# Query and key projections in one PSUM bank, and the row thresholds scaled on ScalarE

## The edit

q and k of a unit are projected into the two halves of one `ps_g` bank, as one use of it, and ScalarE copies both with one instruction into a joint tile. The scaling that makes `thr_bias` moves from VectorE to ScalarE, where it stands ahead of the penalties. The last round of MAX8 signals a semaphore of its own, `found_done`, which ScalarE and GpSimd wait for; VectorE no longer waits for the last MAX8 nor scales.

```diff
--- before.py
+++ after.py
@@ -60,16 +60,16 @@
 
 
 
-G_ORDER = [("q", 0), ("k", 0), ("v", 0, 0),
-           ("q", 1), ("k", 1), ("v", 0, 1),
-           ("q", 2), ("k", 2), ("tx", 0), ("tx", 1),
-           ("q", 3), ("k", 3), ("v", 1, 0),
-           ("q", 4), ("k", 4), ("v", 1, 1),
-           ("q", 5), ("k", 5), ("tc", 0), ("tc", 1), ("ft",), ("q", 6), ("k", 6),
+G_ORDER = [("qk", 0), ("v", 0, 0),
+           ("qk", 1), ("v", 0, 1),
+           ("qk", 2), ("tx", 0), ("tx", 1),
+           ("qk", 3), ("v", 1, 0),
+           ("qk", 4), ("v", 1, 1),
+           ("qk", 5), ("tc", 0), ("tc", 1), ("ft",), ("qk", 6),
            ("fm", 0), ("fm", 1),
-           ("q", 7), ("k", 7)]
+           ("qk", 7)]
 G_PER_IT = len(G_ORDER)
-G_BEFORE = 2 * TT + 2
+G_BEFORE = 2 * TT + 1
 PEELED = 2
 
 
@@ -96,7 +96,7 @@
         return has_batch(it, -2)
     if name[0] in ("tx", "tc"):
         return has_batch(it, 1)
-    if name[0] in ("q", "k"):
+    if name[0] == "qk":
         return has_unit(it, name[1] + 1)
     return has_batch(it, 0)
 
@@ -147,8 +147,9 @@
         xt_hi, xt_lo = sb("xt_hi", [P, EC, T], F32R), sb("xt_lo", [P, EC, T], F32R)
         ct_hi, ct_lo = sb("ct_hi", [P, EC, T], F32R), sb("ct_lo", [P, EC, T], F32R)
 
-        q_pair = sb("q_pair", [P, 2, T])
-        k_pair = sb("k_pair", [P, 2, T])
+
+        qk_pair = sb("qk_pair", [P, 2, 2 * T])
+        q_pair, k_pair = qk_pair[:, :, 0:T], qk_pair[:, :, T:2 * T]
         v_half = sb("v_half", [P, 2, TT, E])
         scores = sb("scores", [P, 2, S_LEN])
         rest = sb("rest", [P, S_LEN])
@@ -207,7 +208,7 @@
         scores_done, scores_copied = sem("scores_done"), sem("scores_copied")
         thr_done, penalty_done, kept_done = sem("thr_done"), sem("penalty_done"), sem("kept_done")
         exp_done, inv_done, prob_done = sem("exp_done"), sem("inv_done"), sem("prob_done")
-        max_done = sem("max_done")
+        max_done, found_done = sem("max_done"), sem("found_done")
         turned, turned_copied = sem("turned"), sem("turned_copied")
         av_done, head_copied, proj_done = sem("av_done"), sem("head_copied"), sem("proj_done")
         head_split, head_high = sem("head_split"), sem("head_high")
@@ -346,28 +347,27 @@
                 pe.wait_ge(g_free, g_count(it, name) - 2)
                 return ps_g[g_bank(it, first_bank[0], name)]
 
-            def project(bank, w, xs_hi, xs_lo, pair):
+            def project(bank, w, xs_hi, xs_lo, pair, at=0):
 
                 for c in range(EC):
                     cols = slice(pair * P, (pair + 1) * P)
                     for n, (a, b) in enumerate(((w_hi[w], xs_hi), (w_hi[w], xs_lo), (w_lo[w], xs_hi))):
-                        last = nc.tensor.matmul(bank[:, 0:T], a[:, c, cols], b[:, c, :],
+                        last = nc.tensor.matmul(bank[:, at:at + T], a[:, c, cols], b[:, c, :],
                                                 start=(c == 0 and n == 0), stop=(c == EC - 1 and n == 2))
                 return last
 
             def project_qk(it, p):
 
                 nxt = (p + 1) % PAIRS
-                bank = general(it, ("q", p))
+                bank = general(it, ("qk", p))
                 if static(it) and it == 0 and nxt % 2 == 0 and nxt > 0:
                     pe.wait_ge(w_split, W_CHUNKS.index(("k", nxt // 2)) + 1)
                 if nxt == 0:
                     pe.wait_ge(x_split, it + 2)
-                project(bank, "q", xt_hi, xt_lo, nxt).then_inc(g_full, 1)
-                bank = general(it, ("k", p))
+                project(bank, "q", xt_hi, xt_lo, nxt)
                 if nxt == 0:
                     pe.wait_ge(c_split, it + 2)
-                project(bank, "k", ct_hi, ct_lo, nxt).then_inc(g_full, 1)
+                project(bank, "k", ct_hi, ct_lo, nxt, T).then_inc(g_full, 1)
 
             def project_v(it, half, chunk):
 
@@ -402,7 +402,7 @@
 
                 u = PAIRS * it + p
                 if not has_unit(it, p + 1) or p == 0:
-                    pe.wait_ge(g_free, g_before(it) if p == 0 else g_count(it, ("k", p - 1)))
+                    pe.wait_ge(g_free, g_before(it) if p == 0 else g_count(it, ("qk", p - 1)))
                 if has_unit(it, p - 1):
                     pe.wait_ge(scores_copied, 2 * u)
                 pe.sem_inc(pe_passed, 1)
@@ -511,11 +511,10 @@
             pe.wait_ge(g_free, 2 * TT - 1)
             pe.wait_ge(x_split, 1)
             pe.wait_ge(w_split, 1)
-            project(ps_g[0], "q", xt_hi, xt_lo, 0).then_inc(g_full, 1)
-            pe.wait_ge(g_free, 2 * TT)
+            project(ps_g[0], "q", xt_hi, xt_lo, 0)
             pe.wait_ge(c_split, 1)
             pe.wait_ge(w_split, 2)
-            project(ps_g[1], "k", ct_hi, ct_lo, 0).then_inc(g_full, 1)
+            project(ps_g[0], "k", ct_hi, ct_lo, 0, T).then_inc(g_full, 1)
 
             def body(it, parity):
                 first_bank[0] = g_first(it, parity)
@@ -580,8 +579,7 @@
                 u = PAIRS * it + p
                 if has_unit(it, p - 1):
                     act.wait_ge(scores_done, 2 * u)
-                empty(it, ("q", p), copy_to(q_pair[:, (p + 1) % 2, :]), slice(0, T))
-                empty(it, ("k", p), copy_to(k_pair[:, (p + 1) % 2, :]), slice(0, T))
+                empty(it, ("qk", p), copy_to(qk_pair[:, (p + 1) % 2, :]))
 
             def copy_scores(it, p):
                 u = PAIRS * it + p
@@ -599,6 +597,8 @@
                 b = (p - lag) % 2
                 if has_unit(it, p - lag - 2):
                     act.wait_ge(turned, 2 * (u - 1))
+                act.wait_ge(found_done, 4 * u + 4)
+                nc.scalar.activation(thr_bias[:, b, :], top[:, b, :, K_TOP - 1], ACT.Copy, scale=BIG).then_inc(thr_done, 1)
                 act.wait_ge(thr_done, u + 1)
                 for j in TILES:
                     nc.scalar.activation(prob[:, b, P_AT[j]:P_AT[j] + WIDTH[j]], scores[:, b, S_AT[j]:S_AT[j] + WIDTH[j]],
@@ -673,9 +673,7 @@
             nc.scalar.activation(gate_t[:], gates[:], ACT.Tanh).then_inc(gates_done, 1)
             act.wait_ge(consts_done, N_CONSTS)
             act.wait_ge(g_full, 2 * TT + 1)
-            copy_to(q_pair[:, 0, :])(ps_g[0][:, 0:T])
-            act.wait_ge(g_full, 2 * TT + 2)
-            copy_to(k_pair[:, 0, :])(ps_g[1][:, 0:T])
+            copy_to(qk_pair[:, 0, :])(ps_g[0][:])
             act.wait_ge(scales_done, 2)
 
             def empty_tokens(it, kind, t, dst):
@@ -790,16 +788,18 @@
                             dve.sem_inc(vec_passed, 1)
                         if r > 0:
                             dve.wait_ge(vec_steps, found[j])
-                        found[j] = step(nc.vector.max(top[:, b, j, 8 * r:8 * r + 8],
-                                                      tile(scores, b, j) if r == 0 else tile(rest, None, j)))
+                        ins = nc.vector.max(top[:, b, j, 8 * r:8 * r + 8],
+                                            tile(scores, b, j) if r == 0 else tile(rest, None, j))
+                        if r < ROUNDS - 1:
+                            found[j] = step(ins)
+                        else:
+                            ins.then_inc(found_done, 1)
                     if r < ROUNDS - 1:
                         for j in TILES:
                             dve.wait_ge(vec_steps, found[j])
                             found[j] = step(nc.vector.match_replace(
                                 tile(rest, None, j), top[:, b, j, 8 * r:8 * r + 8],
                                 tile(scores, b, j) if r == 0 else tile(rest, None, j), REMOVED))
-                dve.wait_ge(vec_steps, steps[0])
-                nc.vector.tensor_scalar(thr_bias[:, b, :], top[:, b, :, K_TOP - 1], BIG, None, ALU.mult).then_inc(thr_done, 1)
 
             def statistics(which, src, done):
 
@@ -943,7 +943,7 @@
 
                 u = PAIRS * it + p - lag
                 b = (p - lag) % 2
-                pool.wait_ge(thr_done, u + 1)
+                pool.wait_ge(found_done, 4 * u + 4)
                 pool.sem_inc(pool_passed, 1)
                 nc.gpsimd.tensor_scalar(max_bias[:, b, :], top[:, b, :, 0], -SCALE, 1.0, ALU.mult, ALU.mult
                                         ).then_inc(max_done, 1)
```

## What the kernel has to compute

```python
def attention(index, memory, Wq, Wk, Wv, W_proj, b_proj):
    q = einsum('bte,hed->bhtd', index, Wq)
    k = einsum('bse,hed->bhsd', memory, Wk)
    v = einsum('bse,hed->bhsd', memory, Wv)
    scores = where(causal, einsum('bhtd,bhsd->bhts', q, k) * HEAD ** -0.5, -inf)
    k_top = max(1, int(0.1 * s))                       # 25
    thresh = top_k(scores, k_top)[0][..., -1:]
    att = softmax(where(scores >= thresh, scores, -inf))
    return (att @ v).transpose(0, 2, 1, 3).reshape(b, t, N_HEAD * HEAD) @ W_proj + b_proj

x = x + tanh(g_xattn[0]) * attention(layernorm(x), ctx_1024, ...)
x = x + tanh(g_ffn[0]) * ffn(layernorm(x))             # bf16, rounded to fp8, one 512 x 512 matmul
```

## The kernel as it stood

| | |
|---|---|
| median of 3 runs | 2468.09 us (2465.7 to 2472.57) |
| the profiled execution, its own time | 2474.7 us |
| its span in the profile | 2472.2 us |
| mean granted TensorE clock | 0.979 |
| TensorE matmul busy | 2267.7 us (92%) |
| VectorE busy | 2223.4 us (90%) |
| GpSimd busy | 1777.6 us (72%) |
| ScalarE busy | 1749.3 us (71%) |

### Its profile

One profiled execution on the slowest core, in us unless ns is written; L12 is line 12 of the kernel. 1 busy time (PEld: TensorE's weight loads), 2 busy tenths in 40 slices (PEclk: granted clock), 3 DMA queues, 4 the chain that ended last, 5 costly groups with the idle time before them and its releaser, 6 DMA issues.

```text
span 2472.2 us, 69132 instructions
## 1 busy us (share of the span) xinstructions
PE 2267.7 (92%) x19968; PEld 1935.4 (78%) x19968; DVE 2223.4 (90%) x11307; ACT 1749.3 (71%) x5558; POOL 1777.6 (72%) x2767
## 2 busy tenths in 40 slices
PE   6879999999999999999999999999999999999994
PEld 5768878788787888778788787887878888788882
DVE  6998999989899999999989898999989989899994
ACT  5756777776677776777767777776767767777773
POOL 4656777767677777777767677777777767677776
PEclk8989999999999999999999999999999999999997
DMA  4221222222222222222222222222222222222222
GB/s 144 99 99 52 95 89 95 70 95 85 90 81 93 78 95 79 95 79 95 78 87 86 96 78 89 85 88 86 95 79 87 86 87 86 88 87 86 79 72 75
DMA packets 80978, 215.72 MB, mean 87 GB/s; under 512 B 7088, under 2 KB 13872, under 8 KB 80560
## 3 DMA queue, kind: packets, MB, share of 16 engines
q10 hardware_dynamic: 35712, 130.04, 15.9%
q1 hardware_dynamic: 44848, 80.62, 9.7%
HBM read 189.66 MB, written 20.97 MB: 85 GB/s over the span
## 4 chain that ended last, share of the span: by engine, by line
PE 45%; DVE 28%; ACT 10%; issue 9%; POOL 7%; ACTq 1%; DMA 0%; DVEq 0%; POOLq 0%; another core or an unknown queue 0%; SPq 0%
PE ps_g L354 18%; DVE rest L798 12%; DVE top L793 12%; PE ps_g L380 10%; PE ps_y L480 5%; PE ps_x L459 4%; PE ps_s L415 3%; POOL prob L966 2%; PE ps_t L436 2%; POOL prob L921 1%; ACT prob L615 1%; ACT prob L604 1%; DVE bn L807 1%; DVE res L896 1%; POOL ct_lo L940 1%
## 5 line engine op out<-in xcount | busy, mean ns | idle before, releaser
L793 DVE MAX8 top<-rest 128x8 f32<-128x256 f32 (+3 forms) x3072 | 759.4, 309 | 0.0
L921 POOL TENSOR_SCALAR prob<-prob,row_inv 128x256 f32<-128x256 f32 (+3 forms) x1024 | 411.5, 421 | 480.1 <-DVE row_inv L776 475.3
L798 DVE MATCH_REPLACE8 rest<-top,rest 128x256 f32<-128x256 f32 (+3 forms) x2048 | 609.8, 308 | 0.0
L615 ACT ACTIVATE prob<-prob,max_bias 128x256 f32<-128x256 f32 (+3 forms) x1024 | 428.4, 428 | 216.7 <-POOL prob L966 216.5
L966 POOL TENSOR_TENSOR prob<-scores,prob 128x320 f32<-128x320 f32 x512 | 438.9, 878 | 80.3 <-ACT prob L604 80.2
L793 DVE MAX8 top<-scores 128x8 f32<-128x256 f32 (+3 forms) x1024 | 258.8, 312 | 155.5 <-ACT scores L592 152.7
L480 PE MATMUL ps_y<-w_out,head_hi 128*128 128x512 f32 x1024 | 382.3, 414 | 5.9 <-DVE res L875 3.9
L354 PE MATMUL ps_g<-xt_hi,wq_hi 128*128 128x256 f32 x1024 | 305.6, 298 | 83.4 <-ACT dense L689 34.3
L604 ACT ACTIVATE prob<-scores,thr_bias 128x256 f32<-128x256 f32 (+3 forms) x1024 | 357.1, 431 | 9.1 <-DVE thr_bias L802 9.1
L354 PE MATMUL ps_g<-ct_hi,wk_hi 128*128 128x256 f32 x1024 | 298.9, 292 | 53.1 <-ACT v_half L567 30.0
L798 DVE MATCH_REPLACE8 rest<-top,scores 128x256 f32<-128x256 f32 (+3 forms) x1024 | 304.7, 308 | 0.0
(11 more groups left out here) (107 smaller groups left out, 5809.8 us busy)
## 6 DMA issues: line engine op xcount, KB each, us to landing
w_out<-w_out_kept ACTq DMA_DIRECT2D x248, 512.0 KB, 3.3
x_in<-in_x SPq DMA_DIRECT2D x32, 512.0 KB, 4.1
x_in<-in_ctx SPq DMA_DIRECT2D x32, 512.0 KB, 4.2
res<-in_x SPq DMA_DIRECT2D x32, 512.0 KB, 3.3
out<-res SPq DMA_DIRECT2D x32, 512.0 KB, 2.9
w_out_kept<-w_out SPq DMA_DIRECT2D x8, 512.0 KB, 3.8
w_out_raw<-in_L_xattn_W_proj SPq DMA_DIRECT2D x8, 256.0 KB, 4.7
res<-in_L_xattn_Wq SPq DMA_DIRECT2D x3, 512.0 KB, 6.6
```

Source lines behind the costliest of these rows:

```text
L615: nc.scalar.activation(at, at, ACT.Exp, bias=max_bias[:, b, j:j + 1], scale=SCALE, accum_out=row_sum[:, b, j:j + 1]).then_inc(exp_done, 1)
L793: found[j] = step(nc.vector.max(top[:, b, j, 8 * r:8 * r + 8], tile(scores, b, j) if r == 0 else tile(rest, None, j)))
L798: found[j] = step(nc.vector.match_replace(tile(rest, None, j), top[:, b, j, 8 * r:8 * r + 8], tile(scores, b, j) if r == 0 else tile(rest, ...
L921: return nc.gpsimd.tensor_scalar(out_, in_, a, b, ALU.mult, ALU.mult)
```

## Measured

New time over old: 0.9975, so close to no change.

| | before | after |
|---|---|---|
| median of 12 runs | 2469.69 us (2465.7 to 2475.94) | 2463.6 us (2459.17 to 2467.87) |
| ratio, 95% interval | | 0.9975 (0.9964 to 0.9985) |
| span of the profiled execution | 2472.2 us | 2462.4 us |
| mean granted TensorE clock | 0.979 | 0.982 |
| TensorE matmul busy | 2267.7 us | 2253.2 us |

The changed kernel is faster by 0.25%, about 6 us, where 0.8% had been forecast. Of the 14.5 us by which TensorE's busy time falls in the table, 7.5 us are 31 matmuls of the dense layer that the later trace lacks (256 records and 64.2 us before, 225 and 56.7 us after).

What follows compares the result with a forecast made beforehand. No single engine was taken to bound the kernel; the last chain lay 45% on TensorE, 28% on VectorE. VectorE's gain and 5 us for the bank, against 6 us for later penalties, summed to 20 us less: 2448 us, range 2418 to 2476.

Steps and rivals of the forecast that it cites:

- VectorE gains 12 to 33 us: Threshold scaling between two searches: 0.17 to 0.26 us a unit off VectorE, counted only where VectorE holds the chain.
- One bank for q and k is worth 5 us: Turns of the two shared banks: one bank eases TensorE's waits for v and dense copies, 5 us counted.
- On ScalarE the joint copy and the scaling cancel: ScalarE's total stays even: one 512-column copy saves about 0.18 us, the scaling adds some 0.2 us ahead of the penalties.
- The later penalties cost about 6 us in a few chains per batch: Penalties on ScalarE start about 0.2 us later in a few chains per batch: about 6 us lost.
- The strongest way to the other side: Later penalties delay GpSimd's subtraction and low parts of x and ctx: 0.6 us a batch, 19 us, nothing gained on VectorE.

## Looking back

### Why the prediction was right in its direction and wrong in its size

The prediction was 2448 us, 20 us less than the 2468.09 us that it started from; measured were 2463.6 us against 2469.69 us before, 6 us less (ratio 0.9975, 0.9964 to 0.9985). The direction held, and the time lies within the stated range, 2418 to 2476 us, but the size was three times too large. That the direction held is in part luck: VectorE's gain of 24 us and the 5 us that had been put for the bank would have been used up by the 29 us lost on ScalarE, had the bank not given more.

The main cause: the scaling of the thresholds costs 29 us on ScalarE, where the prediction had put 6. With the instruction left out and a constant in its place the changed kernel took 0.9858 of the time before, and with the instruction back, writing to a tile that nobody reads, 0.9975 again. What it costs depends on where it stands: left out beside three of the eight head pairs of a batch (p = 2, 5, 6) and kept beside the other five, the kernel took 0.9882. So three places in a batch cost 23 us, about 0.24 us each time (23 us / 96), nearly the whole 0.25 us by which the instruction moves what follows it. The other five cost 6 us together, no more than the uncertainty of that difference.

The traces show the same place by place. The table has the time in us from the start of a unit's score matmuls on TensorE to the start of the next unit's, as a mean over 25 batches, the fifth to the twenty-ninth, of one profiled execution of each kernel. The units p = 0, 3 and 4 take 9.42 or 9.43 us in all of them.

| | p = 1 | p = 2 | p = 5 | p = 6 |
|---|---|---|---|---|
| the kernel before | 10.29 | 8.05 | 8.54 | 5.65 |
| two banks, the scaling taken off VectorE and put nowhere | 9.81 | 8.05 | 8.53 | 5.65 |
| one bank, the scaling on VectorE | 9.84 | 8.05 | 8.54 | 5.87 |
| one bank, no scaling | 9.48 | 8.05 | 8.53 | 5.87 |
| the changed kernel | 9.43 | 8.28 | 8.78 | 6.10 |

So the change gains at p = 1 and loses at p = 2, 5 and 6, and the scaling on ScalarE is what loses there, but for 0.22 us at p = 6 that come with the bank. Over 32 batches these four places come out nearly even, a loss of 2 us, so that what is left of the gain in these executions lies at p = 7. That unit is left out of the table: the loop takes two batches at a turn, and in every second batch TensorE stands at p = 7 for 1.8 to 3.7 us before, and 1.7 to 2.8 us after, with nothing visible to wait for. Why these stops differ is open.

Step by step:

- *VectorE gains 12 to 33 us, since it holds the chain in part of the units only.* Right in size, and only in part for the reason given. With the scaling taken off VectorE and put nowhere, a constant in place of the thresholds and the same semaphore after the last MAX8 as in the change, the kernel took 0.9903 of the time before (0.9883 to 0.9923), 24 us less. With q and k in one bank the same step is 16 us (0.9924 to 0.9858). The prediction expected the gain in the lighter units, without a value projection beside them, where it took VectorE's search for the slower part. The table has none of it at p = 2, 5 and 6; it stands at p = 1, beside a value projection, where TensorE's wait for v halves (30.0 to 15.8 us in all), and at p = 7, in the batches where the loop turns (15.8 us on average before, 15.0 in this run, against 11.7 us in both kernels in the other batches). That the size came out is therefore luck in part. VectorE's wait for scores grew by 61 us in this run, which at first sight looks as if nothing were gained; a first explanation made that error and fell.
- *One bank for q and k is worth 5 us.* Undersized. Alone it is 19 us (ratio 0.9924, 0.9909 to 0.9940). TensorE's wait for v ahead of the k projection, 30.0 us before in 21 waits, is gone. The prediction had taken it as hidden behind other waits, and that holds only in part: the wait for prob_t grew from 5.1 to 29.7 us. By the table the bank alone takes 0.45 us a batch off p = 1 and adds 0.22 us at p = 6, which makes 7 us of the 19; the rest is seen at p = 7 and not explained. With VectorE relieved, the bank is worth 11 us (0.9903 to 0.9858), and with the scaling on ScalarE only 2 us (0.9982 to 0.9975).
- *On ScalarE the joint copy and the scaling cancel.* This is the step that failed, and with it the size of the next term. In busy time the balance is nearly even: copies of q and k 190.7 us before and 150.2 us after, the scaling 57.4 us. But the two lie at different places. The joint copy saves time in a stretch where ScalarE waits for TensorE's projection (321.8 us in all before the copies of q and k, 360.2 us before the joint copy), so much of the saving can only turn into waiting. The scaling stands between the copies of the scores and the penalties, where ScalarE works without a gap in the trace of one p = 5, and beside p = 2, 5 and 6 the copies of xt, ct and prob_t that TensorE waits for come right behind.
- *The later penalties cost about 6 us in a few chains per batch.* The mechanism was right, the term was nearly five times too small: 29 us. TensorE's waits for xt, ct and prob_t are 59.6 us with the scaling and 28.2 us without it, a difference of 31.4 us.
- *The strongest way to the other side: 0.6 us lost in each batch through the later penalties, 19 us in all, with no gain on VectorE.* The loss came about, a little larger: three places at 0.24 us are 0.7 us a batch. The gains from VectorE and from the bank came about too, which is why the kernel isn't slower. The path named there, through GpSimd's low parts of x and ctx, is at most one of the three: at p = 6 TensorE waits first for prob_t and at last for the low part of ctx, 0.6 to 0.7 us in both kernels. Which of these two sets the loss at p = 6 was not separated.

The terms add up: 24 us from VectorE, 11 us more from the bank, 29 us lost on ScalarE, and 6 us are left. They are taken in this order, and each is uncertain by 5 to 7 us; with two banks the scaling on ScalarE costs 20 us (0.9903 to 0.9982), and the bank then adds the 2 us named above.

The scaling also delays the penalties by a little more than its own length. In the profile it takes 0.22 us, the penalties start 0.25 us after its start, and without it they started 0.32 us after the start of a copy of 0.43 us, that is 0.11 us before that copy ended. The penalties wait for the scaling to end, and this overlap is lost; no run left out the wait alone. The Trainium skill (ScalarE: Activation LUTs, section What ACT_TABLE_LOAD costs) gives 186 ns and 0.833 ns a column for an ACTIVATE with immediate scale and bias, which makes an estimate of 189 ns here, and an overlap of about 93 ns between neighbours. The trace has 224 ns on average, which is longer and decides here, and an overlap of 0.11 us, close to that of the Trainium skill.

### What to carry to other kernels

Before an operation moves to an engine with a lower busy share, look at what that engine does in order right behind the new place, and who waits for it: an even balance of busy time says nothing where the saved part lies ahead of a wait and the added part ahead of a copy that another engine needs. Price the move by place: count the places in a loop where a waiting engine stands behind it, and take the full delay there and next to nothing elsewhere. And when two edits come together, time each alone: here one of them gave 19 us by itself and the pair 6 us.

### What the runs showed of the hardware that was not expected

An ACTIVATE on 4 columns took 224 ns, while a copy of 256 columns out of PSUM took 372 ns: the small one is far from free. The joint copy of 512 columns took 587 ns against 745 ns for the two copies of 256 (373 + 372), so merging saved 158 ns of busy time a unit. The copy of v, of the same size, took 563 ns; why the joint copy is 24 ns longer was not tried.
